# Constants, semaphore zeroing and the choice of experts moved out of the way at three stage starts

### What is the reference?

```python
x = x + _L0_attn_ref(_layernorm(x), ...)                 # state-space mixer
x = x + _L0_ffn_ref(_layernorm(x), ...)                  # attention, then 4 experts
x = x + _L1_attn_ref(_layernorm(x), ...)                 # decay mixer
x = x + _L1_ffn_ref(_layernorm(x), ...)                  # 16 experts and a shared one

# attention (in _L0_ffn_ref; n_head 16)
h = _layernorm(x, ln_w, ln_b)
h = depthwise_conv3(h, conv_w)
q, k, v = jnp.split(h @ attn_w, 3, axis=-1)
q = q * cos + _rotate_half(q) * sin
k = k * cos + _rotate_half(k) * sin
p = softmax(where(causal, q @ k.T / sqrt(D), -1e30))
x = x + (p @ v) @ proj_w

# decay mixer
xz = x @ W_in
xc, z = jnp.split(xz, 2, axis=-1)
xc = _layernorm(_silu(depthwise_conv4(xc)), ln_gamma, ln_beta)
xp = xc @ W_xproj
delta = clip(softplus(xp[..., :1]), 1e-06, 10.0)
decay = clip(exp(delta[..., None] * A), 1e-06, 1.0)
y = xc * einsum('bsn,bsin->bsi', Bm * Cm, decay) + xc * D
out = y * _silu(z) @ W_out

# last experts
scores = sigmoid(flat @ Wg.T)
topk_idx, topk_w = _route(scores, bias_corr)   # best 2 of 4 groups, then best 4 of 16
hid = relu(einsum('th,eih->eti', flat, W1)) ** 2
y = einsum('eti,ehi->eth', hid, W2)
out = einsum('eth,te->th', y, cw) + relu(flat @ Ws1.T) ** 2 @ Ws2.T
```

### What was edited?

In stage B, VectorE's conversion of constants (`consts`) becomes a step of the list, placed at -45, after the second normalisation of batch 0 (-46) and ahead of its taps (-43); TensorE's wait for weights and mask goes into the first `heads`, and ScalarE's wait for the converted selectors into its first `weight`. In stage D the zeroing of the semaphores for stage E goes behind the first four gathers. In stage E the waits for weights go to the steps that first read them, each quarter of the experts' weights gets a semaphore of its own, and hidden products 0 to 5 and the shared expert's output stand between the pieces of batch 0's choice of experts.

```diff
--- before.py
+++ after.py
@@ -924,6 +924,8 @@
         (33, ("valued", 0), ("values", 1)), (34, ("valued", 1)))
 
     EARLY = -26
+
+    CONSTS = -45
 
     def __init__(self, m):
         self.m = m
@@ -987,6 +989,8 @@
         out = []
         for n in range(self.PREP[0][0] - 40, 10 * (N + L + 2)):
             q, u = divmod(n, 10)
+            if n == self.CONSTS:
+                out.append(("consts",))
             if n == self.EARLY:
                 out.append(("load", 0))
             if q % 2 and u == 0 and q > 0:
@@ -1073,9 +1077,6 @@
 
     def pe(self, e):
         m, s, ring, ident = self.m, self.s, self.ring, self.m.ident
-        e.wait_ge(s["d_w"], 80)
-        e.wait_ge(s["ready"], 1)
-
         def bank(*step):
             r = self.uses[step]
             if r >= 2:
@@ -1091,6 +1092,9 @@
                 ins.then_inc(s["prod"], 1)
 
         def heads(b, j4):
+            if b == 0 and j4 == 0:
+                e.wait_ge(s["d_w"], 80)
+                e.wait_ge(s["ready"], 1)
             e.wait_ge(s["hc"], b + 2)
             o = bank("heads", b, j4)
             col = ((j4 // 2) + 2 * (j4 % 2)) * 128
@@ -1257,6 +1261,8 @@
 
         def weight(q, u):
             n = 10 * q + u
+            if n == 0:
+                e.wait_ge(s["ready"], 2)
             e.wait_ge(s["st"], n + 1)
             if n >= 8:
 
@@ -1279,20 +1285,19 @@
                 e.wait_ge(*self.made["route", g // 2 - 1, 6])
             e.activation(self.yf[:, g % 2, :], self.end, ACT.Copy).then_inc(s["end"], 1)
 
-        e.wait_ge(s["ready"], 2)
         self.walk(rstd=rstd, rstd2=rstd2, flipped=flipped, high=high, middle=middle, valued=valued, rowed=rowed, weight=weight,
                   pved=pved, featured=featured, route=self.route.act_steps(e))
 
     def dve(self, e):
         m, s, ring, own = self.m, self.s, self.ring, self.m.own["dve"]
-        e.wait_ge(s["d_w"], 80)
-        e.tensor_copy(m.maskb, self.mask).then_inc(s["ready"], 1)
-        e.wait_ge(s["hc"], 1)
-        self.route.dve(e)
-        e.wait_ge(s["d_sel"], 32)
-        for j in range(2):
-            ins = e.tensor_copy(self.sel[:, 4 * j:4 * j + 4, :].rearrange(FLAT), self.pt[j][0:96])
-        ins.then_inc(s["ready"], 1)
+        def consts():
+            e.wait_ge(s["d_w"], 80)
+            e.tensor_copy(m.maskb, self.mask).then_inc(s["ready"], 1)
+            self.route.dve(e)
+            e.wait_ge(s["d_sel"], 32)
+            for j in range(2):
+                ins = e.tensor_copy(self.sel[:, 4 * j:4 * j + 4, :].rearrange(FLAT), self.pt[j][0:96])
+            ins.then_inc(s["ready"], 1)
 
         def stats(b):
             dve_stats(e, own, lambda i: m.X[:, 4 * b + i, :], self.sb).then_inc(s["moments"], 1)
@@ -1387,7 +1392,7 @@
             rr = m.R2[:, 4 * b + 2 * j:4 * b + 2 * j + 2, :].rearrange(FLAT)
             e.tensor_tensor(rr, rr, self.end, ALU.add).then_inc(s["end"], 1)
 
-        self.walk(stats=stats, norm=norm, stats2=stats2, norm2=norm2, taps=taps, turned=turned, swapped=swapped, most=most,
+        self.walk(consts=consts, stats=stats, norm=norm, stats2=stats2, norm2=norm2, taps=taps, turned=turned, swapped=swapped, most=most,
                   rowed=rowed, backed=backed, projected=projected, route=self.route.dve_steps(e))
 
     def pool(self, e):
@@ -2092,6 +2097,8 @@
                 e.indirect_dma_start(self.gy[i % 4], None, self.c.rows_y,
                                      bass.IndirectOffsetOnAxis(ap=self.c.posy[:, i:i + 1], axis=0)).then_inc(
                                          *self.d_gy.over(i))
+            if b == 0:
+                m.clear(e, 3)
 
         def zx(b):
             e.wait_ge(s["gate"], b + 1)
@@ -2109,6 +2116,9 @@
 
 
     PIECES = 18
+
+    START = (range(5), ("hidden", 0, 0), range(5, 8), ("hidden", 0, 1), range(8, 15), ("down", 0, 0, 0), ("down", 0, 0, 1),
+             ("hidden", 0, 2), range(15, 17), ("hidden", 0, 3), ("hidden", 0, 4), range(17, 18), ("hidden", 0, 5))
 
     def __init__(self, m):
         self.m = m
@@ -2135,16 +2145,19 @@
         self.s = {n: m.sem("e_" + n) for n in (
             "d_w", "moments", "rstd", "nt", "prod", "sig", "ms", "gp", "gmax", "rkd", "rkp", "cw", "up", "relu", "hid",
             "dn", "acc")}
-        self.d_e = m.sem("e_d_e")
+        self.d_e = [m.sem(f"e_d_e{g}") for g in range(4)]
         self.steps = self.order()
 
     def order(self):
-        out = [("prep", 0, p) for p in range(self.PIECES)]
+        out = []
+        for what in self.START:
+            out += [("prep", 0, p) for p in what] if isinstance(what, range) else [what]
         for b in range(NB):
             at = 0
-            out += [("hidden", b, 0), ("hidden", b, 1), ("hidden", b, 2), ("down", b, 0, 0), ("down", b, 0, 1)]
+            if b:
+                out += [("hidden", b, 0), ("hidden", b, 1), ("hidden", b, 2), ("down", b, 0, 0), ("down", b, 0, 1)]
             for x in range(16):
-                if x < 15:
+                if x < 15 and (b or x > 2):
                     out.append(("hidden", b, 3 + x))
                 for i in range(2):
                     out.append(("down", b, 1 + x, i))
@@ -2167,9 +2180,9 @@
         e.dma_start(self.ws2, d["Ws2_t"].rearrange("(k p) m -> p k m", p=128)).then_inc(s["d_w"], 16)
         for g in range(4):
             e.dma_start(self.w1[:, 8 * g:8 * g + 8, :], d["W1_t"][4 * g:4 * g + 4].rearrange(
-                "e (k p) m -> p (e k) m", p=128)).then_inc(self.d_e, 16)
+                "e (k p) m -> p (e k) m", p=128)).then_inc(self.d_e[g], 16)
             e.dma_start(self.w2[:, 4 * g:4 * g + 4, :], d["W2_t"][4 * g:4 * g + 4].rearrange(
-                "e p m -> p e m")).then_inc(self.d_e, 16)
+                "e p m -> p e m")).then_inc(self.d_e[g], 16)
         for b in range(NB):
             e.wait_ge(s["acc"], 34 * (b + 1))
             e.dma_start(m.out.rearrange("b (i p) c -> b p i c", p=128)[b],
@@ -2178,7 +2191,6 @@
 
     def pe(self, e):
         m, s, ring, ident = self.m, self.s, self.ring, self.m.ident
-        e.wait_ge(s["d_w"], 64)
 
         def prep(b, p):
             nf = self.nf[b % 2]
@@ -2211,8 +2223,10 @@
                 e.wait_ge(*ring.done(3 * b + 1))
             if n >= 2:
                 e.wait_ge(s["hid"], n - 1)
-            if j == 2 and b == 0:
-                e.wait_ge(self.d_e, 128)
+            if b == 0 and j == 0:
+                e.wait_ge(s["d_w"], 64)
+            if b == 0 and j >= 2 and j % 4 == 2:
+                e.wait_ge(self.d_e[j // 4], 32)
             for k in range(2):
                 w = self.ws1[:, k, 128 * j:128 * j + 128] if j < 2 else self.w1[:, 2 * (j - 2) + k, :]
                 ins = e.matmul(self.up[n % 2], w, self.nf[b % 2][:, k, :], start=k == 0, stop=k == 1)
@@ -2431,7 +2445,7 @@
                 for n, g in enumerate(stages):
                     g.pool(e)
                     m.stage_end(e, n + 1)
-                    if n < 3:
+                    if n < 2:
                         m.clear(e, n + 1)
 
 
```

### What does the profiler show before the change?

How to read it: one execution, slowest core, us unless ns; L and a number is a source line. 1 busy time by engine, 2 the same in 40 slices (tenths; PEclk the granted TensorE clock), 3 DMA queues, 4 the chain that set the end, 5 groups by cost and what they waited for, 6 DMA issues and landing times.

```text
span 3298.1 us, 40712 instructions
## 1 busy us (share of the span) xinstructions
PE 2797.9 (85%) x13719; PEld 1690.4 (51%) x13782; DVE 2179.4 (66%) x3948; ACT 1567.0 (48%) x2311; POOL 1024.4 (31%) x702
## 2 busy tenths in 40 slices
PE   7778877887764689999987999958889987999999
PEld 3344544554552355555554666634444444666666
DVE  0698898899894667777533222226777785777776
ACT  2667667766761245555541111137777781111111
POOL 0887788788881211111101000011112000010000
PEclk9898999999866899999998999979999998999999
DMA  3354454444452765456513000010000002000000
GB/s 109 79 112 98 105 110 104 104 111 108 106 113 62 195 177 97 78 88 93 84 58 133 25 24 23 15 49 14 7 7 14 1 1 58 7 7 13 7 7 13
DMA packets 116392, 215.75 MB, mean 65 GB/s; under 512 B 14464, under 2 KB 72576, under 8 KB 114528
## 3 DMA queue, kind: packets, MB, share of 16 engines
q1 hardware_dynamic: 93136, 119.96, 15.5%
q0 software_dynamic: 23056, 93.21, 12.8%
HBM read 124.39 MB, written 43.12 MB: 51 GB/s over the span
## 4 chain that ended last, share of the span: by engine, by line
PE 52%; ACT 5%; DVE 5%; issue 4%; DMA 1%; SPq 0%; POOL 0%; ACTq 0%; DVEq 0%; POOLq 0%
PE PS L1507 7%; PE PS L2218 7%; PE PS L2236 6%; PE PS L1529 4%; PE PS L1798 3%; PE PS L1171 2%; PE PS L1848 2%; ACT Z L1956 2%; PE PS L1806 2%; PE PS L1150 2%; PE PS L1153 2%; PE PS L1098 2%; PE PS L1128 1%; PE PS L1866 1%; PE PS L1197 1%
## 5 line engine op out<-in xcount | busy, mean ns | idle before, releaser
L701 POOL TENSOR_TENSOR Z<-Z 128x1024 f32<-128x1024 f32 x256 | 651.4, 2653 | 108.7 <-PE PS L471 108.4
L651 DVE TENSOR_TENSOR_SCAN Z<-PS,Z 128x1024 f32<-128x1024 f32 x256 | 582.7, 2277 | 8.1 <-ACT PS L583 8.1
L471 PE MATMUL PS<-Z 128*128 128x128 f32 x2048 | 316.3, 303 | 134.9 <-DVE Z L664 126.8
L471 PEld LDWEIGHTS PS<-Z 128*128 128x128 f32 x2048 | 260.8, 156 | 282.3 <-DVE Z L651 140.5
L583 ACT ACTIVATE PS<-Z 128x511 f32<-128x511 f32 x512 | 331.6, 682 | 86.4 <-DVE Z L651 85.7
L1265 ACT ACTIVATE Z<-PS 128x512 f32<-128x512 f32 x320 | 188.9, 596 | 263.2 <-PE PS L1153 256.4
L2218 PE MATMUL PS<-Z 128*128 128x512 f32 x576 | 274.0, 601 | 17.6 <-DVE Z L2351 17.6
L439 PE MATMUL PS<-Z 128*128 128x512 f32 x512 | 256.0, 617 | 36.7 <-ACT Z L518 35.9
L2269 ACT ACTIVATE Z<-PS 128x512 f32<-128x512 f32 x144 | 85.9, 596 | 417.5 <-PE PS L2218 417.5
L1359 DVE TENSOR_REDUCE Z<-PS 128x1 f32<-128x512 f32 (+2 forms) x384 | 182.6, 507 | 116.8 <-PE PS L1129 111.8
L1956 ACT ACTIVATE Z<-Z 128x2048 f32<-128x2048 f32 x128 | 252.5, 1997 | 12.7 <-PE PS L1848 8.5
(11 more groups left out here) (276 smaller groups left out, 4930.0 us busy)
## 6 DMA issues: line engine op xcount, KB each, us to landing
Z<-Z POOLq DMA_DIRECT2D x120, 512.0 KB, 4.7
Z<-rows_b SPq DMA_DIRECT2D x128, 256.0 KB, 3.1
Z<-scr SPq DMA_DIRECT2D x256, 128.0 KB, 5.2
rows_n<-in_L_ffn_expert_wv POOLq DMA_DIRECT2D x32, 528.0 KB, 7.5
scr<-Z SPq DMA_DIRECT2D x32, 384.0 KB
Z<-in_L_ffn_expert_wv SPq DMA_DIRECT2D x4, 2048.0 KB, 15.8
rows_y<-Z SPq DMA_DIRECT2D x35, 128.0 KB, 1.7
Z<-in_L_attn_x SPq DMA_DIRECT2D x8, 512.0 KB, 9.0
```

The lines of the kernel that those rows point to most:

```text
L471: ins = e.transpose(o[:, c * 128:(c + 1) * 128], self.h(k, c // 2)[:, c % 2, i * 128:(i + 1) * 128], ident)
L651: e.tensor_tensor_scan(h, a, h, 0.0, ALU.mult, ALU.add).then_inc(s["scan"], 1)
L701: e.tensor_tensor(self.h(k, f), self.du[b % 2][:, 2 * f:2 * f + 2, :], b3(self.Bs[k % 2], 1, [128, 2, 512]), ALU.mult).then_inc(s["hin"], 1)
```

### What were the times without the change?

| what | value |
|---|---|
| time, median of 3 runs | 3306.77 us (3303.45 to 3311.58) |
| profiled execution, its own time | 3300.31 us |
| span in the profile | 3298.1 us |
| TensorE (PE) busy | 2797.9 us, 85% |
| VectorE (DVE) busy | 2179.4 us, 66% |
| ScalarE (ACT) busy | 1567.0 us, 48% |
| GpSimd (POOL) busy | 1024.4 us, 31% |

### What was predicted before the run?

The prediction took a single chain of dependent operations at each edited stage's start to bound the time until products flow. Gains of 10.5 + 2.2 + 11 = 23.7 us gave 3283 us, range 3275 to 3294 us.

### What happened to the run time?

New time over old: 0.9963, so close to no change.

| | before | after |
|---|---|---|
| time, median of 6 executions beside each other | 3307.36 us | 3296.41 us (3286.13 to 3299.54) |
| ratio | | 0.9963, 95% interval 0.9947 to 0.9979 |
| time, second comparison (23 and 12 executions) | 3308.16 us | 3288.74 us |
| ratio | | 0.9941, 95% interval 0.9919 to 0.9963 |
| span in the profile | 3298.1 us | 3297.3 us |

The kernel is faster: 11 us in the first comparison, 19 us in the second, where 23.7 us were forecast. Weighting the two ratios by their intervals gives 0.9955, so about 15 us.

The account below looks back on a forecast made before the run.

Parts of the forecast that it names:

- 10.5 us in the attention stage: Start of the attention stage: normalisation begins near 1030.0 instead of 1041.25, taps near 1041.4 instead of 1051.95; 10.5 us gained.
- 2.2 us in the decay mixer: Start of the decay mixer: semaphore zeroing moves behind GpSimd's first fetches of expert rows, which head the chain; about 2.2 us gained.
- 11 us in the last experts: Start of the last experts: the 5.31 us weight wait goes whole, and interleaving fills 6 of TensorE's 10.1 us; together 11 us.
- conversions of constants: Attention stage, VectorE: conversions now stand before the taps, end when the last table has landed, 1041.3, so taps begin near 1041.4.
- Last experts, the wait for weights, 5.3 us forecast: Start of the last experts: VectorE's 5.31 us wait for weights that the normalisation doesn't read goes whole.
- Last experts, the interleaving, 6 us forecast: Before TensorE's third hidden product: 6 of 10.1 us gained; VectorE's work doesn't shrink, choice ends no earlier than some 2 us later.
- The prediction's own counter-case: Gathers and scores bound by unmoved landings, VectorE's backlog eats the interleaving, a lower clock takes the remaining 5.3 us: 3308 us.

### Why the forecast gain was too large

The prediction said 3283 us (3275 to 3294), the sum of 10.5 us in the attention stage, 2.2 us in the decay mixer and 11 us in the last experts. The kernel took 3296.41 us, and 3288.74 us in a second comparison, so about 15 us were gained. The second time falls inside the range and the first does not; the intervals of the two ratios overlap, and both gains are short of the forecast. What was gained came from two moved waits: 9.0 us in the attention stage and 6.7 us in the last experts. The main cause of the shortfall is that putting the choice of experts among the first products was worth nothing in the end: with the moved waits alone the last stage took 553.5 us from its barrier to the end, and with the interleaving as well 553.9 us, against 560.2 us before. It brought TensorE 6.3 us ahead within 35 us of the barrier, and TensorE lost 6.5 us in the next 36 products, waiting for VectorE and working at a lower clock.

- **Attention stage, 10.5 us forecast: 9.0 us measured, nearly right.** VectorE's normalisation started at the barrier and no longer behind 9.00 us of waiting, and the first taps came 12.97 or 12.98 us after the barrier instead of 21.4 to 21.9. The stage lasted 688.6 us on average over four profiles with the edit, 697.6 us over four without. One step in it missed: the conversions of constants were said to set the time of the taps. They didn't; they ended 1.9 us ahead. Instead the first normalisation took 3.65 us, not 1.38, and the 10.70 us from the start of normalisation to the taps grew by these 2.3 us.
- **Decay mixer, 2.2 us forecast: 0.7 us at the first transposes, none seen at the end.** The forecast was that the gathers of expert rows, which head the chain there, would start earlier by the time of the zeroing and bring all of it through. The sum counted their departure and not their landing. The first gather left 0.30 us after the barrier instead of 2.91, but the last of four rows' additions came at 12.89 instead of 13.52 us. They now land more slowly, 1.0 to 2.3 us apart instead of 0.6 to 0.9. With this edit alone the kernel took 3311.58 us against 3305.98 us, ratio 1.0011 (0.9992 to 1.0031). The stage's own length differs by 9 us between executions of the same code, so the sign of the effect is open. Whether the other weights' transfers, issued at the same time, slow the gathers was not tried.
- **Last experts, the wait for weights, 5.3 us forecast: right, and slightly more.** With the waits alone moved the stage lost 6.7 us, of which TensorE's idle time is 6.3.
- **Last experts, the interleaving, 6 us forecast: the step that failed.** The sum counted 6 of the 10.11 us for which TensorE had stood before its third hidden product, and put nothing against what would come after it. Up to the third expert's output products the 6 us were there: TensorE reached them 35.0 us after the barrier with the interleaving and 41.4 us with the waits alone. But VectorE finished the choice 33.6 us after the barrier. The forecast had it no earlier than some 2 us after its place in the kernel before (30.3 us); with the waits alone it ended at 25.2 us. After it VectorE owed accumulations and the next batch's statistics and normalisation. TensorE waited 1.36 and 1.73 us for these. After those waits its granted clock was low again, and the 36 products took 12.21 us at 0.78 instead of 8.78 us at 1.00. Together that is the 6.5 us. The clock is a share of TensorE's higher level, 2.4 GHz, and the lower level is 1.2 GHz: a hidden product took 3.76 us at the lower and 1.88 us at the higher.
- **The slow clock at the stage's start** cost less. In the first 35 to 41 us TensorE was at 0.71 in both kernels, and the same 80 products took 28.5 us with the interleaving and 27.1 us without, 1.4 us more.
- **The prediction's own counter-case** named both, VectorE's backlog and a lower clock after the new pattern; its sum counted neither, and it expected them to take the gain of the moved wait too, which they did not. As a test of this account, the second batch's preparation was begun later in the changed kernel. The waits of 1.36 and 1.73 us went, and the stage took 552.4 us, 1.4 us less. But a wait of 2.60 us came before that batch's transposes, and the hidden product after them took 2.67 us, so 1.1 of the forecast 6 us are all that was kept. Whether another order keeps more is open.

The Trainium skill, "TensorE: Matmul & The Clock Gate", "Part 1: The HAM clock gate", says that the throttled state is the default and that activity releases it; the trace agrees, with 0.60 granted in the first 10 us after the barrier, in which TensorE was busy for 5.25 us, and 1.00 in the last 503.61 us of the stage, in which it was busy for 491.75 us.

The range also left out how far the time differs from one execution to the next. In one set of 35 executions the kernel before took from 3291.25 to 3327.17 us, and in eight profiles the first stage, the same code in all, ended anywhere from 1021.3 to 1039.2 us. So single profiles of before and after (spans of 3298.1 and 3297.3 us) suggested that nothing was gained. TensorE's clock goes with it: in the first stage it was busy for 786.6 us at a granted clock of 0.90 in the shortest and for 798.9 us at 0.88 in the longest. Why the clock differs was not tried.

### What carries over to other kernels?

Take waits off the chain at a stage's head first; here the 9.0 and 6.7 us of two such waits account for all of the 15 us. Before filling an idle stretch of TensorE, ask what the engine that hands over the data will owe afterwards, and whether TensorE will then wait and lose its clock. To see it, pick a product some way behind the filled stretch, read when each kernel reaches it, and compare idle and busy time of the same products up to it and after it: a gain can be there at one mark and gone at the next. And when one profile's untouched stage moves by as much as the whole forecast, read each stage from its own barrier, in several profiles.

### What did the runs show of the hardware that was not expected?

- VectorE's four normalising instructions of 128x256 took 3.65 us while GpSimd cleared buffers (memsets of 0.98 and 1.84 us) and 1.38 us otherwise, in all four profiles with the attention stage's edit; in the kernel before, where they ran 8.6 us after the memsets' end, they took 1.38 us. The Trainium skill, "SBUF — State Buffer", "SBUF: two separate sides", says that GpSimd and certain VectorE operations exclude each other at a shared port for a whole instruction. The 2.27 us more agree with that, but no run here moved the memsets, so it is argued and not shown.
- Four gathers that left 2.6 us earlier landed only 0.6 us earlier as a group, while the first of them came 3.7 us earlier.
- TensorE was busy without a break for 8.00 us in the changed last stage, from 8 to 16 us after the barrier, at a granted clock of 0.50. Later, waits of 1.36 and 1.73 us with 1.13 us of products between them were followed by the low clock again: a hidden product took 3.62 us.
- The first stage's end was spread over 18 us in eight profiles of the same instructions, with a mean granted clock of 0.928 to 0.932 over the span.
